# Seven gathers between the layers, 32 copies of each quad of rows, five row buffers

## The chip, the cores and the metric

The kernel runs on one core of a Trainium2 chip. The metric is device time in microseconds (us) of one execution. Engines are called as in the profile: PE (TensorE, matmuls; PEld its weight loads), DVE (VectorE), ACT (ScalarE), POOL (GpSimd) and SP (SyncE, which here only issues transfers).

## What is computed

A recommendation model: 39 embedding rows of 16 numbers for each of 1024 samples, three layers of a compressed interaction network, and a small closing network.

```python
e = stack([tbl_f[ids[:, f]] for f in range(39)], axis=1)      # 1024 x 39 x 16
x0 = xk = e
for idx, (W, b) in enumerate(three_layers):                   # W: 39 x fk x 128
    z = relu(einsum('bhd,bkd,hks->bsd', x0, xk, W) + b)
    xk, kept = z[:, :64], z[:, 64:]                           # the last layer keeps all of z
    direct.append(kept)
h = concatenate([sum(concatenate(direct, 1), -1), dense_ctx], 1)
y = relu(relu(h @ W_top1 + b_top1) @ W_top2 + b_top2) @ W_top3
```

## The kernel before, in words

The batch is cut into 32 tiles of 32 samples; a tile's field is then a row of 512 numbers (32 samples x 16). All 32 tiles go through the same stages, which overlap between neighbouring tiles.

**Rows of a tile.** POOL gathers the table rows with ten indirect transfers a tile (`gather`, line 335, the transfer at line 343) into `gathered`, which holds four tiles: those of tiles 0 to 3 stand at the start of the program, those of tile k + 4 stand in tile k, one behind each of POOL's nine subtractions and one more at the tile's end (lines 361 to 369). SP then writes them to a scratch in HBM (`store`, line 215), repeats them there (`repeat`, line 222), and writes many copies of every quad of four rows to a second scratch, `x0c` (`copy`, line 242). From the first scratch `sides` (line 258) loads what layer 0 needs, `left_sb` and `right_sb`; from the copies `spread` (line 270) fetches a quad at a time, so that each of the 128 partitions holds it. A fetch fills one of six buffers (`QUAD_RING`) of `x0_rows`, and five fetches make a tile.

**Layouts of the copies.** `LAYOUTS` (line 30) gives five layouts of `x0c`, one for each group of seven tiles. Each has the number of copies, the distance between copies, that between quads, and the length of a row: tiles 0 to 6 have 16 copies that stand 11,264 numbers apart, tiles 7 to 13 have 16 copies without gaps, tiles 14 to 20 have 32 copies without gaps, tiles 21 to 27 have 16 copies of single rows, fetched in four parts, and tiles 28 to 31 have 32 copies with gaps. A fetch of 16 copies reads each copy for eight partitions, one of 32 copies for four.

**Layers 1 and 2.** In each, ten pairs of products (DVE, line 536) go from `x0_rows` and the layer's input in `z_ps` into `kept` or `passing_ps`. A pair of kind W is multiplied by whole weights (line 406). A pair of kind P or D is split in two: ACT rounds it to `high` (line 623), and `low` is what is left, taken by POOL for P (line 354) and by DVE for D (line 546); PE contracts the two parts (lines 414, 415 and 428), `low` three pairs behind. `KINDS` gives POOL the pairs 0, 2, 4, 6 of layer 1 and 1, 3, 5, 7, 9 of layer 2.

**Between the layers.** DVE multiplies the sides for the tile after next (`pair_products`, line 556), once ACT has put the left rows into `spare_ps` (`take_left`, line 612, which waits for `sides`), and adds up the results of the tile before (lines 566 and 569). PE runs layer 0 of the next tile (line 385) and ACT takes layer 1's result (line 626). At the tiles 8, 16 and 24 the closing network runs on a batch of tiles that has ended, between the pairs of layer 2 (PE, into `spare_ps`); the last batches come at tile 31 and behind it.

**SP's order in tile k** (lines 318 to 327): the first fetch of tile k + 1, the sides of tile k + 2, `store`, `repeat` and `copy` of tile k + 3, then the other four fetches of tile k + 1. A fetch waits until the products that used its buffer have been made.

## Time and profile before

| | |
|---|---|
| median of 3 runs | 1424.59 us (1423.49 to 1425.73) |
| the profiled execution: its own time | 1425.34 us |
| its span in the trace | 1423.5 us |
| PE busy | 1285.5 us, 90% of the span |
| DVE busy | 1120.5 us, 79% |
| POOL busy | 999.5 us, 70% |
| ACT busy | 676.9 us, 48% |
| HBM read, written | 277.79 MB, 38.47 MB |

The span is shorter than the execution's own time by 1.8 us, which lie around the program. Shares of busy time are means over the whole run; a tile's own stretch is read from the timeline, from the first product of its layer 1 to that of the next tile.

### The profile page before, as it was taken

How to read it: one execution, taken by the hardware profiler on the slowest of the kernel's cores; microseconds unless marked ns; L12 is line 12 of the kernel's file. 1: busy time of each engine (PE TensorE's matmuls, PEld its weight loads, DVE VectorE, ACT ScalarE, POOL GpSimd, SP SyncE). 2: the span in 40 equal slices, each digit the busy share in tenths (PEclk: the TensorE clock that was granted, in tenths of full speed). 3: DMA queues.
4: the chain of work that ended last, by engine and by line, in shares of the span. 5: the costliest groups of instructions: out<-in, count | busy, mean ns of one | idle time of the engine just before them, and what ended most of it. 6: DMA issues, size and time to landing. Idle time of an engine off the chain costs nothing.

```text
span 1423.5 us, 12756 instructions
## 1 busy us (share of the span) xinstructions
PE 1285.5 (90%) x4188; PEld 787.1 (55%) x4188; DVE 1120.5 (79%) x964; ACT 676.9 (48%) x774; POOL 999.5 (70%) x612
## 2 busy tenths in 40 slices
PE   0739999999999999999999999999999999999998
PEld 0416555555555655565655565565555656556656
DVE  1538889878886988898987698988888698889882
ACT  1215554544454544555454455454544555445552
POOL 6808877767884777877776687777777677765652
PEclk9969999999999999999999999999999999999998
DMA  7978988777888588987656466667777777755310
GB/s 218 193 212 217 219 186 207 196 198 199 219 214 190 146 199 218 222 242 255 248 208 216 136 236 222 221 171 195 208 197 204 210 210 216 244 203 195 137 75 1
DMA packets 97539, 281.29 MB, mean 198 GB/s; under 512 B 13359, under 2 KB 23343, under 8 KB 78464
## 3 DMA queue, kind: packets, MB, share of 16 engines
q1 hardware_dynamic: 87232, 277.82, 68.1%
q0 software_dynamic: 10240, 2.64, 1.8%
q8 instruction: 33, 0.54, 0.2%
q14 instruction: 34, 0.28, 0.1%
HBM read 277.79 MB, written 38.47 MB: 222 GB/s over the span
## 4 chain that ended last, share of the span: by engine, by line
PE 28%; POOL 24%; issue 16%; DMA 14%; DVE 13%; ACT 3%; SPq 2%; ACTq 0%; DVEq 0%; POOLq 0%
POOL low L354 16%; DMA right_sb<-x0t 11%; POOL gathered L343 8%; DVE kept L536 6%; PE z_ps L414 6%; PE z_ps L406 6%; PE z_ps L428 5%; PE z_ps L415 5%; PE z_ps L385 3%; DVE low L546 2%; DVE passing_ps L536 2%; DMA x0t<-gathered 2%; ACT high L623 2%; PE spare_ps L460 1%; DVE right_sb L556 1%
## 5 line engine op out<-in xcount | busy, mean ns | idle before, releaser
L354 POOL TENSOR_TENSOR low<-kept,high 128x1024 fp32r<-128x1024 f32 x288 | 691.1, 2402 | 344.5 <-ACT high L623 311.4
L536 DVE TENSOR_TENSOR kept<-x_rows,z_ps 128x1024 f32<-128x1024 f32 x448 | 534.8, 1211 | 81.1 <-ACT z_ps L626 53.9
L623 ACT ACTIVATE high<-kept 128x1024 fp32r<-128x1024 f32 x288 | 305.1, 1059 | 303.9 <-DVE kept L536 200.3
L414 PE MATMUL z_ps<-high,w_high 128*128 128x512 f32 x960 | 420.2, 438 | 26.4 <-ACT high L623 26.2
L428 PE MATMUL z_ps<-low,w_high 128*128 128x512 f32 x960 | 363.2, 458 | 43.2 <-POOL low L354 43.2
L415 PE MATMUL z_ps<-high,w_low 128*128 128x512 f32 x960 | 390.2, 406 | 0.0
L343 POOL DMA_INDIRECT gathered<-in_table,index_sb x320 | 308.2, 963 | 63.8 <-issue 50.4
L546 DVE TENSOR_TENSOR low<-passing_ps,high 128x1024 fp32r<-128x1024 f32 x192 | 234.0, 1219 | 113.4 <-PE z_ps L428 65.6
L406 PE MATMUL z_ps<-kept,w_whole 128*128 128x512 f32 (+1 forms) x640 | 308.7, 600 | 15.1 <-DVE kept L536 15.1
L428 PEld LDWEIGHTS z_ps<-low,w_high 128*128 128x128 f32 x960 | 180.0, 195 | 174.6 <-issue 92.5
L414 PEld LDWEIGHTS z_ps<-high,w_high 128*128 128x128 f32 x960 | 188.8, 197 | 126.1 <-ACT high L623 53.9
L385 PE MATMUL z_ps<-right_sb,w_sb 120*128 120x512 f32 (+1 forms) x448 | 202.2, 603 | 48.3 <-DVE right_sb L556 48.3
L536 DVE TENSOR_TENSOR passing_ps<-x_rows,z_ps 128x1024 f32<-128x1024 f32 x192 | 234.5, 1221 | 0.0
L415 PEld LDWEIGHTS z_ps<-high,w_low 128*128 128x128 f32 x960 | 188.8, 197 | 42.9 <-issue 7.2
L623 ACT ACTIVATE high<-passing_ps 128x1024 fp32r<-128x1024 f32 x192 | 196.8, 1025 | 26.0 <-PE z_ps L428 9.5
L406 PEld LDWEIGHTS z_ps<-kept,w_whole 128*128 128x128 f32 (+1 forms) x640 | 118.3, 189 | 127.8 <-issue 114.0
L556 DVE TENSOR_TENSOR right_sb<-right_sb,spare_ps 120x2048 f32<-120x2048 f32 x64 | 126.3, 2015 | 76.9 <-ACT spare_ps L612 76.9
L626 ACT ACTIVATE z_ps<-z_ps,columns_sb 64x512 f32<-64x512 f32 x128 | 83.2, 650 | 192.5 <-PE z_ps L428 189.6
L385 PEld LDWEIGHTS z_ps<-right_sb,w_sb 120*128 120x128 f32 (+1 forms) x448 | 86.5, 194 | 146.1 <-issue 132.9
L612 ACT ACTIVATE spare_ps<-left_sb 120x512 f32<-120x512 f32 x32 | 19.1, 596 | 129.0 <-DMA right_sb<-x0t 129.0
L626 ACT ACTIVATE direct<-z_ps,columns_sb 64x512 f32<-64x512 f32 (+1 forms) x96 | 65.3, 680 | 15.5 <-PE z_ps L385 10.7
L626 ACT ACTIVATE hidden<-spare_ps,columns_sb 128x256 f32<-128x256 f32 (+2 forms) x30 | 11.3, 428 | 57.6 <-PE spare_ps L451 37.3
(22 smaller groups left out, 151.2 us busy)
## 6 DMA issues: line engine op xcount, KB each, us to landing
x_rows<-x0c SPq DMA_DIRECT2D x125, 1024.0 KB, 7.5
right_sb<-x0t SPq DMA_DIRECT2D x32, 1792.0 KB
x_rows<-x0c SPq DMA_DIRECT2D x140, 256.0 KB, 5.9
x0c<-x0t SPq DMA_DIRECT2D x22, 640.0 KB
x0c<-x0t SPq DMA_DIRECT2D x28, 320.0 KB
left_sb<-x0t SPq DMA_DIRECT2D x96, 80.0 KB
x0t<-x0t SPq DMA_DIRECT2D x32, 234.0 KB, 3.0
gathered<-in_table,index_sb POOLq DMA_INDIRECT x320, 6.0
```

The source lines that it names most:

```text
L343: nc.gpsimd.indirect_dma_start(out=gathered[:, n, g, :], out_offset=None, in_=table, in_offset=bass.IndirectOffsetOnAxis(ap=index_sb[:, at ...
L354: nc.gpsimd.tensor_tensor(low_of(k, la, j), product_of(k, la, j), high_of(k, la, j).bitcast(f32), ALU.subtract).then_inc(s_low_gpsimd[la], 1)
L385: last = nc.tensor.matmul(z, w0_sb[0:rows, c, :], right_sb[0:rows, k % 2, c, :], start=(c == 0), stop=(c == SPREAD - 1))
L406: last = nc.tensor.matmul(z, w_whole[la][0:p, 2 * i + n, :], product_of(k, la, j)[0:p, n, :], start=(j == 0 and n == 0), stop=(ends and n ...
L414: nc.tensor.matmul(z, w_high[la][0:p, 2 * i + n, :], moving, start=(j == 0 and n == 0), stop=False)
L415: last = nc.tensor.matmul(z, w_low[la][0:p, 2 * i + n, :], moving, start=False, stop=False)
L428: last = nc.tensor.matmul(z, w_high[la][0:p, 2 * i + n, :], low_of(k, la, j)[0:p, n, :], start=False, stop=(ends and n == 1))
L536: nc.vector.tensor_tensor(product_of(k, la, j), rows, xk, ALU.mult).then_inc(s_prod[la], 1)
L546: nc.vector.tensor_tensor(low_of(k, la, j), product_of(k, la, j), high_of(k, la, j).bitcast(f32), ALU.subtract).then_inc(s_low_vector[la], 1)
L556: nc.vector.tensor_tensor(right, right, spare_ps[0:PAIR_ROWS, :, :].broadcast_to([PAIR_ROWS, b - a, COLS]), ALU.mult).then_inc(s_prod[0], 1)
L623: nc.scalar.activation(high_of(k, la, j), product_of(k, la, j), ACT.Copy).then_inc(s_high[la], 1)
L626: nc.scalar.activation(dst, src, ACT.Relu, bias=bias).then_inc(done, 1)
```

## The change

Three things are changed.

- The gathers of tile k + 4 stand elsewhere on POOL: seven behind the last subtraction of layer 1 and one each behind those of the pairs 1, 3 and 5 of layer 2 (`GATHERS_BEHIND`).
- All tiles have the layout of tiles 14 to 20: 32 copies of each quad, without gaps. Writing them takes two transfers a tile of 640 KB each, and a quad is fetched by one transfer.
- `x0_rows` has five buffers in place of six. The first fetch of the next tile stands with the other four, behind `copy`, and waits for the first two pairs of this tile's layer 2.

```diff
--- before.py
+++ after.py
@@ -20,27 +20,19 @@
 L0_TAIL = (BLOCKS - 1) * OWN_ROWS
 REPEATS = 3
 PAIR_PIECES = (0, 4)
+COPIES = 32
 SCRATCH_ROWS = OWN_ROWS + REPEATS * FIELDS
 CHUNKS = 20
 PAIRS = CHUNKS // 2
 QUAD = 4
 QUADS = CHUNKS // QUAD
-QUAD_RING = 6
-QUAD_COLS = QUAD * COLS
-LAYOUTS = [
-    (16, 5 * QUAD_COLS + 1024, QUAD_COLS, COLS),
-    (16, QUAD_COLS, 16 * QUAD_COLS, COLS),
-    (32, QUAD_COLS, 32 * QUAD_COLS, COLS),
-    (16, CHUNKS * (COLS + 128), QUAD * (COLS + 128), COLS + 128),
-    (32, 5 * QUAD_COLS + 128, QUAD_COLS, COLS),
-]
-GROUP = -(-TILES // len(LAYOUTS))
-COPY_SPACE = 32 * (5 * QUAD_COLS + 1024)
+QUAD_RING = 5
 GATHER = 128
 GATHERS = OWN_ROWS * SAMPLES // GATHER
 GATHERED_RING = 4
 
 KINDS = {1: "PDPDPDPWWW", 2: "WPDPWPDPDP"}
+GATHERS_BEHIND = {1: {6: 7}, 2: {1: 1, 3: 1, 5: 1}}
 LAG = 3
 VECTOR_LAG = 2
 ALL = [(la, j) for la in (1, 2) for j in range(PAIRS)]
@@ -136,7 +128,7 @@
 
         x0t = nc.dram_tensor("x0t", (TILES, SCRATCH_ROWS * SAMPLES, DIM), f32, kind="Internal").ap()
 
-        x0c = nc.dram_tensor("x0c", (TILES, COPY_SPACE), f32, kind="Internal").ap()
+        x0c = nc.dram_tensor("x0c", (TILES, QUADS, COPIES, QUAD * COLS), f32, kind="Internal").ap()
 
         s_ids = sem("ids_loaded")
         s_index = sem("index_ready")
@@ -204,9 +196,6 @@
         stage = kept[:, :, :, :].rearrange("p r n c -> p (r n c)")
         split_stage = {1: stage[:, 0:2 * n_split[1] * SIZE], 2: stage[:, 2 * n_split[1] * SIZE:2 * (n_split[1] + n_split[2]) * SIZE]}
 
-        def spread_done(at):
-            return 16 * sum(1 if LAYOUTS[n // QUADS // GROUP][3] == COLS else QUAD for n in range(at % QUAD_RING, at + 1, QUAD_RING))
-
         block = ctx.enter_context(nc.Block())
 
 
@@ -227,33 +216,13 @@
                 sp.dma_start(bass.AP(after.tensor, after.offset, [[piece, 16], [FIELDS * COLS, REPEATS], [1, piece]]),
                              bass.AP(once.tensor, once.offset, [[piece, 16], [0, REPEATS], [1, piece]])).then_inc(s_repeated, 16)
 
-            def copies_of(k, first, end, q, outer):
-
-                copies, pitch, quad, row = LAYOUTS[k // GROUP]
-                at = x0c[k, first * pitch + q * quad:COPY_SPACE]
-                return bass.AP(at.tensor, at.offset, [[pitch, end - first], outer, [1, QUAD_COLS]])
-
-            def copy_parts(k):
-                return 2 if LAYOUTS[k // GROUP][3] == COLS else 2 * QUADS
-
-            def copied(k):
-                return 16 * sum(copy_parts(n) for n in range(k % 4, k + 1, 4))
-
             def copy(k):
 
-                copies, pitch, quad, row = LAYOUTS[k // GROUP]
-                half = copies // 2
+                half = COPIES // 2
                 for a in range(2):
-                    if row == COLS:
-                        start = rows_of(k, QUAD * a, SCRATCH_ROWS)
-                        quads = bass.AP(start.tensor, start.offset, [[0, half], [2 * QUAD_COLS, QUADS], [1, QUAD_COLS]])
-                        sp.dma_start(copies_of(k, half * a, half * (a + 1), 0, [quad, QUADS]), quads).then_inc(s_copied[k % 4], 16)
-                    else:
-                        for q in range(QUADS):
-                            at = x0c[k, half * a * pitch + q * quad:COPY_SPACE]
-                            start = rows_of(k, QUAD * (2 * q + a), SCRATCH_ROWS)
-                            rows = bass.AP(start.tensor, start.offset, [[0, half], [COLS, QUAD], [1, COLS]])
-                            sp.dma_start(bass.AP(at.tensor, at.offset, [[pitch, half], [row, QUAD], [1, COLS]]), rows).then_inc(s_copied[k % 4], 16)
+                    start = rows_of(k, QUAD * a, SCRATCH_ROWS)
+                    quads = bass.AP(start.tensor, start.offset, [[0, half], [2 * QUAD * COLS, QUADS], [1, QUAD * COLS]])
+                    sp.dma_start(x0c[k, :, half * a:half * (a + 1), :].rearrange("q n c -> n q c"), quads).then_inc(s_copied[k % 4], 16)
 
             def sides(k):
 
@@ -275,16 +244,11 @@
                 if tile >= 0:
                     sp.wait_ge(s_prod[2], PAIRS * tile + 2 * quad + 2)
                 if q == 0:
-                    sp.wait_ge(s_copied[k % 4], copied(k))
-                copies, pitch, quad, row = LAYOUTS[k // GROUP]
+                    sp.wait_ge(s_copied[k % 4], 2 * 16 * (k // 4 + 1))
+                copies = x0c[k, q, :, :].unsqueeze(1)
                 r = (QUADS * k + q) % QUAD_RING
-                if row == COLS:
-                    sp.dma_start(x0_rows[:, r, :, :].rearrange("p c s -> p (c s)"),
-                                 copies_of(k, 0, copies, q, [0, 128 // copies])).then_inc(s_x0[r], 16)
-                else:
-                    for i in range(QUAD):
-                        at = x0c[k, q * quad + i * row:COPY_SPACE]
-                        sp.dma_start(x0_rows[:, r, i, :], bass.AP(at.tensor, at.offset, [[pitch, copies], [0, 128 // copies], [1, COLS]])).then_inc(s_x0[r], 16)
+                sp.dma_start(x0_rows[:, r, :, :].rearrange("p c s -> p (c s)"),
+                             copies.broadcast_to([COPIES, 128 // COPIES, QUAD * COLS])).then_inc(s_x0[r], 16)
 
             sp.dma_start(index_sb[:, :], ids).then_inc(s_ids, 16)
             sp.dma_start(base_sb[:, :], base).then_inc(s_ids, 16)
@@ -316,14 +280,13 @@
                 if k == 1:
                     sides(1)
             for k in range(TILES):
-                spread(k + 1, 0)
                 if k + 2 < TILES:
                     sides(k + 2)
                 if k + 3 < TILES:
                     store(k + 3)
                     repeat(k + 3)
                     copy(k + 3)
-                for q in range(1, QUADS):
+                for q in range(QUADS):
                     spread(k + 1, q)
             sp.wait_ge(s_yr, len(BATCHES))
             sp.dma_start(out.rearrange("b one -> one b"), y_sb[:, :]).then_inc(s_stored, 16)
@@ -363,10 +326,9 @@
                 for la in (1, 2):
                     for j in of_kind(la, "P"):
                         subtract(k, la, j)
-                        gather(k + 4, g)
-                        g += 1
-                for g in range(g, GATHERS):
-                    gather(k + 4, g)
+                        for _ in range(GATHERS_BEHIND[la].get(j, 0)):
+                            gather(k + 4, g)
+                            g += 1
 
 
         @block.tensor
@@ -516,7 +478,7 @@
 
                 at = QUADS * k + j // 2
                 if la == 1 and j % 2 == 0:
-                    dve.wait_ge(s_x0[at % QUAD_RING], spread_done(at))
+                    dve.wait_ge(s_x0[at % QUAD_RING], 16 * (at // QUAD_RING + 1))
                 if j == 0:
                     dve.wait_ge(s_z[la - 1], 3 * k + 3 if la == 1 else 3 * k + 2)
                 if KINDS[la][j] == "D":
```

POOL, from the pair 7 of layer 2 on into the next tile (`low` is a subtraction; `high1` and `high2` tell of which layer, `rows_written_to_scratch` marks the first gather of a tile). Before:

```order
L354 TENSOR_TENSOR low<-kept,high 128x1024 [waits contract_steps2,high2_ready]
L343 DMA gathered<-in_table,index_sb 128x16 x2
L354 TENSOR_TENSOR low<-kept,high 128x1024 [waits contract_steps2,high1_ready]
L343 DMA gathered<-in_table,index_sb 128x16 [waits rows_written_to_scratch]
L354 TENSOR_TENSOR low<-kept,high 128x1024 [waits contract_steps2,high1_ready]
L343 DMA gathered<-in_table,index_sb 128x16
L354 TENSOR_TENSOR low<-kept,high 128x1024 [waits contract_steps1,high1_ready]
L343 DMA gathered<-in_table,index_sb 128x16
L354 TENSOR_TENSOR low<-kept,high 128x1024 [waits contract_steps1,high1_ready]
L343 DMA gathered<-in_table,index_sb 128x16
```

In the changed kernel, where the lines 354 and 343 are 317 and 306, from the same pair on:

```order
L317 TENSOR_TENSOR low<-kept,high 128x1024 [waits contract_steps2,high2_ready] x2
L317 TENSOR_TENSOR low<-kept,high 128x1024 [waits contract_steps2,high1_ready] x2
L317 TENSOR_TENSOR low<-kept,high 128x1024 [waits contract_steps1,high1_ready] x2
L306 DMA gathered<-in_table,index_sb 128x16 [waits rows_written_to_scratch]
L306 DMA gathered<-in_table,index_sb 128x16 x6
L317 TENSOR_TENSOR low<-kept,high 128x1024 [waits contract_steps1,high2_ready]
L306 DMA gathered<-in_table,index_sb 128x16
L317 TENSOR_TENSOR low<-kept,high 128x1024 [waits contract_steps1,high2_ready]
L306 DMA gathered<-in_table,index_sb 128x16
L317 TENSOR_TENSOR low<-kept,high 128x1024 [waits contract_steps1,high2_ready]
L306 DMA gathered<-in_table,index_sb 128x16
```

Six subtractions now follow one another, the last two of layer 2 and the four of layer 1; then come seven gathers, and three more between the subtractions of layer 2.

SP, from the sides of one tile to those of the next (`x_rows` is the buffer of the fetches, line 282). Before:

```order
L268 DMA right_sb<-x0t 128x7x512
L219 DMA x0t<-gathered 128x160 [waits rows_gathered1]
L227 DMA x0t<-x0t 16x3x1248 [waits rows_written_to_scratch]
L250 DMA x0c<-x0t 8x5x2048 x2
L282 DMA x_rows<-x0c 128x1x2048 [waits products2_ready] x4
L282 DMA x_rows<-x0c 128x1x2048 [waits row_copies_written0,products2_ready]
L265 DMA left_sb<-x0t 40x512 [waits contract_steps0,rows_repeated]
```

In the changed kernel, with the fetches at line 250:

```order
L250 DMA x_rows<-x0c 128x1x2048 [waits products2_ready] x4
L234 DMA left_sb<-x0t 40x512 [waits contract_steps0,rows_repeated]
L234 DMA left_sb<-x0t 40x512 x2
L237 DMA right_sb<-x0t 128x7x512
L208 DMA x0t<-gathered 128x160 [waits rows_gathered0]
L216 DMA x0t<-x0t 16x3x1248 [waits rows_written_to_scratch]
L225 DMA x0c<-x0t 16x5x2048 x2
L250 DMA x_rows<-x0c 128x1x2048 [waits row_copies_written2,products2_ready]
```

Four fetches and then the next tile's first one stand ahead of the sides before; now five fetches of one tile do. `copy` has 16 copies a transfer in place of eight here.

## Rows read from the trace of the kernel before

**Rows 1.** Timeline, DVE: first product of tiles 1, 16 to 19, 29, 30 (start us, us, work).

```profile
116.21 1.21 DVE L536 TENSOR_TENSOR kept<-x_rows,z_ps 128x1024 f32<-128x1024 f32 x1
...
743.47 1.21 DVE L536 TENSOR_TENSOR kept<-x_rows,z_ps 128x1024 f32<-128x1024 f32 x1
...
795.58 1.21 DVE L536 TENSOR_TENSOR kept<-x_rows,z_ps 128x1024 f32<-128x1024 f32 x1
...
833.48 1.21 DVE L536 TENSOR_TENSOR kept<-x_rows,z_ps 128x1024 f32<-128x1024 f32 x1
...
873.95 1.21 DVE L536 TENSOR_TENSOR kept<-x_rows,z_ps 128x1024 f32<-128x1024 f32 x1
...
1286.23 1.21 DVE L536 TENSOR_TENSOR kept<-x_rows,z_ps 128x1024 f32<-128x1024 f32 x1
...
1322.89 1.21 DVE L536 TENSOR_TENSOR kept<-x_rows,z_ps 128x1024 f32<-128x1024 f32 x1
```

**Rows 2.** Timeline, POOL, layer 1 of tile 18: subtract, gather, subtract.

```profile
840.75 2.39 POOL L354 TENSOR_TENSOR low<-kept,high 128x1024 fp32r<-128x1024 f32 x1
843.30 0.96 POOL L343 DMA_INDIRECT gathered<-in_table,index_sb  x1 [0.16 <-issue]
844.28 2.39 POOL L354 TENSOR_TENSOR low<-kept,high 128x1024 fp32r<-128x1024 f32 x1
```

**Rows 3.** Timeline, PE, tile 18 ([idle before, who ended it]).

```profile
843.20 0.73 PE L428 MATMUL z_ps<-low,w_high 128*128 128x512 f32 x2 [1.44 <-POOL low L354]
```

**Rows 4.** Stretches of tiles 18 and 29 (PEclk is the granted clock's share).

```profile
core 0: us, PE busy (x) PEld busy (x) DVE busy (x) ACT busy (x) POOL busy (x), PEclk, DMA share, GB/s
841.00:848.00 7.00, 5.12 (x15) 3.42 (x14) 4.65 (x5) 3.76 (x5) 6.64 (x5) 0.76 0.42 134
848.00:874.00 26.00, 26.00 (x83) 15.28 (x83) 22.75 (x21) 12.68 (x15) 17.82 (x11) 1.00 0.53 190
1286.00:1323.00 37.00, 37.00 (x127) 23.17 (x126) 35.05 (x32) 20.63 (x23) 21.71 (x10) 1.00 0.56 195
```

**Rows 5.** Timeline, POOL, tile 29, which has no gathers.

```profile
1287.42 7.15 POOL L354 TENSOR_TENSOR low<-kept,high 128x1024 fp32r<-128x1024 f32 x3 [1.24 <-PE z_ps L428]
...
1311.14 2.38 POOL L354 TENSOR_TENSOR low<-kept,high 128x1024 fp32r<-128x1024 f32 x1 [10.88 <-ACT high L623]
```

**Rows 6.** Stretches in which DMA does little but fetches (last: DMA share, GB/s).

```profile
36.00:56.00 20.00, 12.60 (x25) 6.89 (x26) 10.86 (x9) 6.33 (x8) 15.12 (x17) 0.83 1.03 219
824.00:836.00 12.00, 12.00 (x48) 8.54 (x47) 11.60 (x11) 8.37 (x10) 11.31 (x9) 1.00 0.99 382
```

**Rows 7.** DMA issues, tiles 9 to 12 (KB each, median us to landing).

```profile
x_rows<-x0c SPq DMA_DIRECT2D x20, 1024.0 KB, 11.0
```

**Rows 8.** DMA issues, tiles 15 to 20.

```profile
x_rows<-x0c SPq DMA_DIRECT2D x25, 1024.0 KB, 5.2
```

**Rows 9.** Waits, whole run (us in total, times, longest).

```profile
ACT spare_ps L612 <- DMA right_sb<-x0t: 129.0, 21, 17.7
```

**Rows 10.** Timeline, ACT, tile 29: the left rows are taken.

```profile
1297.49 0.58 ACT L612 ACTIVATE spare_ps<-left_sb 120x512 f32<-120x512 f32 x1
```

**Rows 11.** Timeline, SP's DMA queue: fetches for tile 19.

```profile
861.08 8.43 SPq L282 DMA_DIRECT2D x_rows<-x0c  x4
```

**Rows 12.** Timeline, SP's DMA queue, start of the run.

```profile
45.47 2.96 SPq L219 DMA_DIRECT2D x0t<-gathered  x1
65.11 0.60 SPq L227 DMA_DIRECT2D x0t<-x0t  x1
```

**Rows 13.** Timeline, ACT, start of the run.

```profile
97.00 0.60 ACT L612 ACTIVATE spare_ps<-left_sb 120x512 f32<-120x512 f32 x1 [17.70 <-DMA right_sb<-x0t]
```

**Rows 14.** Timeline, POOL, gathers at the start of the run.

```profile
15.74 0.95 POOL L343 DMA_INDIRECT gathered<-in_table,index_sb  x1 [0.30 <-issue]
16.99 1.95 POOL L343 DMA_INDIRECT gathered<-in_table,index_sb  x1 [0.30 <-issue]
```

**Rows 15.** Timeline, DVE, beside those gathers.

```profile
16.10 4.22 DVE L588 TENSOR_TENSOR w_low<-kept,w_high 128x1792 fp32r<-128x1792 f32 x2 [5.47 <-ACT w_high L710]
```

**Rows 16.** Stretch of tile 16, PE on the closing network's tile alone.

```profile
743.00:796.00 53.00, 10.29 (x40) 1.00 0.57 201
```

## The prediction

> **What bounds the kernel now.** I first cut the run into tiles, by the timeline of DVE: a tile reaches from the first product of its layer 1 to that of the next [rows 1]. Tile 18 takes 873.95 - 833.48 = 40.47 us. Tile 29 takes 1322.89 - 1286.23 = 36.66 us, with the same products, subtractions and matmuls. Gathers are for four tiles ahead, so the tiles 28 to 31 have none; that is what tells the two apart, and the 3.81 us between them are the prize.
>
> The timeline of POOL shows how. In layer 1 of tile 18 a subtraction starts at 840.75, a gather at 843.30, the next subtraction at 844.28 [rows 2]: 3.53 us from one to the next, of which the gather takes about 1.1. Tile 29 has three subtractions in 7.15 us, 2.38 each [rows 5]. PE needs the results: at 843.20 it has stood idle until a subtraction of POOL ended, 1.44 us in that one wait [rows 3]. The stretch around it, 841 to 848, has PE busy for 5.12 of 7 us and a granted clock of 0.76, so part of it ran at 1.2 GHz after the idle time; then, from 848 to 874, PE is busy for 26 of 26 us at full clock, 2.4 GHz. In tile 29 it is busy for 37 of 37 us, at full clock [rows 4]. So tile 29 is bound by PE, and tile 18 by POOL for one stretch in layer 1 and by PE for the rest. Layer 2 has gathers in tile 18 too, and PE does not wait there.
>
> The third reading is of the transfers. At the start of the run, where the fetches read 16 copies, the DMA engines are full (share 1.03) and move 219 GB/s; beside tile 18, whose successor has 32 copies, they are as full (0.99) and move 382 GB/s [rows 6]. A fetch of 1024 KB lands 11.0 us after its issue in tiles 9 to 12 and 5.2 us after it in tiles 15 to 20 [rows 7, 8]. The slow fetches push back the sides behind them: ACT waits for those 21 times, 129.0 us in all [rows 9].
>
> **The change part by part.** *Gathers.* None is added or removed; ten a tile move. Six subtractions now follow one another, as in tile 29, and layer 1 should lose POOL's wait. Seven gathers fall between the layers. In tile 29 POOL is idle there for 10.88 us [rows 5]. Gathers in a row start 1.25 us apart [rows 14], so seven take 1.1 + 6 x 1.25 = 8.6 us: they fit, with 2.3 us to spare. The three in layer 2 stand where three stood in tile 18, beside which PE did not wait [rows 4], and two subtractions without a gather follow. So I take the period of a tile as 36.66 us. Its bounds are those two rows: no lower than 36.66, since PE is full; no higher than 40.47 by gathers that cost what they cost now.
>
> A rule of the Trainium skill speaks against this. First the row: two gathers took 1.95 and 1.90 us in place of 0.95 while DVE ran the two subtractions that make `w_low` [rows 14, 15]. The GPSIMD Engine Reference (1. Specifications) says that GpSimd shares its SBUF interfaces with VectorE, and is held up by instructions of VectorE that have two SBUF inputs. The `w_low` subtraction has two, `kept` and `w_high`, and the trace agrees. By that rule the seven gathers lose nothing, because the instructions of DVE between the layers have one input in PSUM (`spare_ps`, `z_ps`, `passing_ps`) or are sums over one tile. If they were held all the same, that is a rival below.
>
> *Layout and copies.* From tile 0 on the fetches are those of tiles 14 to 20, 5.2 us in place of 11. A tile then moves five fetches of 1024 KB, 2032 KB of sides, 1280 KB of copies and 0.4 MB besides, together about 9 MB; at 382 GB/s that is 24 us of the 36.66. `copy` writes 640 KB more in the tiles with 16 copies: 1.7 us of DMA, behind the sides and far ahead of the next fetches, hence at nothing; without that cover it would move the next fetch, whose spare time comes now.
>
> *Five buffers and SP's order.* The first fetch for tile 19 that waits for products is issued at 861.08 [rows 11], 12.9 us ahead of the first product of tile 19 [rows 1]. That is now the point for the first quad; the others keep their distance, since products of layer 2 and of layer 1 follow at the same pace. Landing takes 5.2 us [rows 8], so 7 us are to spare and I cost it at nothing. `copy` and `store` now stand ahead of the first fetch, but `store` finds its gathers landed: the tenth is issued in layer 2, before the sides, in place of layer 1 of the next tile. The sides keep their place behind the last fetch, with the same queue ahead of them. In tile 29 ACT takes the left rows 11.3 us into the tile without a wait [rows 10, 1], and DVE needs them 3 us later, so sides that land within 14 us cost nothing. Late next would be PE itself.
>
> *The sum.* From the start of tile 1 to that of tile 29 it is 1286.23 - 116.21 = 1170.0 us for 28 tiles [rows 1], the tiles 8, 16 and 24 among them. Ordinary tiles become 25 x 36.66 = 916.5. A tile with the closing network takes 795.58 - 743.47 = 52.1 us now; it can fall no lower than 36.66 plus PE's 10.29 us on that network [rows 16], 47.0, and I take 49.1, for its layer 1 had no slow clock to win back and saves 3.0 of the 3.8. Three make 147.3. Together 1063.8, so **-106.2 us**.
>
> *The start.* `store` of tile 1 is issued at 45.47 and landed at 65.11, where the next transfer follows it [rows 12]: 19.6 us behind five fetches at 219 GB/s. At 382 GB/s five fetches take 13.7 in place of 23.9 us, so it comes 10.2 us earlier, less 1.7 for the larger copy of tile 0. The same holds once more for the first fetch of tile 1, which no longer stands ahead of the sides of tile 2: 1 MB, 4.8 us. Those sides hold ACT until 97.00 [rows 13], and DVE and tile 0's layer 2 behind it. 10.2 + 4.8 - 1.7 = 13.3, less another 1.3 for the copies of tiles 1 and 2: **-12 us**. Bounds: +2, if only the larger copies tell, and -18, if sides and stores are no longer held at all.
>
> The profiled execution took 1425.3 us in all, so 1425.3 - 106.2 - 12 = 1307.1. The median of the runs is 0.75 lower; I predict 1306 us. Own range of this case: 1294 (the start at -18 and the three tiles at 47.0) to 1325 (the start at +2 and 0.2 us a tile).
>
> **The rivals.**
> - *The shorter tile crowds its transfers.* The sides then land later than 14 us, or a fetch does not land in time, and a tile stays 0.7 to 1.4 us above 36.66: 1306 + 27 x 0.7 to 1.4, 1325 to 1344 us. For it: 24 us of transfers in 36.66, at three times of the tile. Against: tile 18's fetches and sides keep the same distances. Chance 0.14.
> - *POOL is only the first to be late in layer 1.* Then PE still waits there for ACT or DVE, and half the prize is left: 25 x 1.9 less saved, 1354 us. Against it stands tile 29, with the same ACT and DVE. Chance 0.05.
> - *The gathers are held by DVE.* At 2.25 us from one to the next seven take 15.6 us, 4.7 more than the idle 10.88, and each of the three in layer 2 adds 1 us: the first product of the next tile comes some 5 us later and the tile takes 41.7 us. 25 x 41.7 + 3 x 52.1 is 28.8 more than 1170.0; with the start's -12 that is 1441 us, and as much less as fewer of them are held, down to about no change. It decides from 1.6 us a gather on, where seven fill the idle time. Against: gathers take 0.96 us beside DVE's layers [rows 2]. Chance 0.03.
> - *Slower: 32 copies don't fetch faster in the other tiles.* This is the case in which the change does not do what it says. If place, not the number of copies, made the 382 GB/s, 9 MB at 219 GB/s are 41 us of DMA a tile; with a landing time of 11 to 15 us the five buffers' 12.9 us are used up, which is the point from which it decides, and products wait 2 us or so: 43.5 us a tile against (1170.0 - 3 x 52.1) / 25 = 40.5 now, 25 x 3.0 = 75, 1500 us. The Trainium skill, DMA: Bandwidth & Descriptors (Latency and other measured facts), speaks for it: there rows at a large power of two's distance read slowly, and a few KiB of padding cure it. The trace differs: the padded copies of the start are the slow ones, the unpadded 32 the fast [rows 6]. Chance 0.04.
>
> **How the numbers follow.** The forecast has 0.74. Measurements of this kernel tell 0.2% (3 us) from no change. Forecast and the first two rivals are faster, 0.93; the held gathers split between no change, 0.01, and slower, 0.02; with the slow fetches slower has 0.06. The range takes in the forecast's own and the first rival, 1294 to 1344; what lies above it, the other three, has 0.12.
>
> **What would show it.** Right: tiles of 36.7 us all through; PE busy for over 96% of the span, with no wait for POOL's `low` in layer 1 and full granted clock from tile 2 on; a row of gathers 1.25 us apart that ends before POOL's wait for layer 2; fetches that land in 5 to 6 us everywhere; hardly a wait of ACT for the sides; tile 1 at about 104 us. Wrong: gathers of near 2 us, fetches over 10 us, ACT's wait for the sides still there, or tiles near 40 us.

## The result, and the profile after

The changed kernel takes 1309.14 us (median of 4 runs, 1308.08 to 1310.51), the kernel before 1425.16 us (4 runs beside them, 1423.49 to 1426.41): the ratio is 0.9187, with a 95% interval of 0.9171 to 0.9203. The prediction was 1306 us, with a range of 1294 to 1344. The profiled execution took 1309.73 us, its span is 1307.9.

The page's first part for the changed kernel (busy time, share of the span, instructions) and, from its second part, the row of the granted clock in 40 slices:

```profile
PE 1238.1 (95%) x4188; PEld 771.6 (59%) x4188; DVE 1117.2 (85%) x964; ACT 675.0 (52%) x774; POOL 996.0 (76%) x612
...
PEclk9879999999999999999999999999999999999998
```

PE does the same 4188 matmuls in 47 us less busy time (1285.5 before), since the stretches at 1.2 GHz are gone from the middle of the run. The answer to [rows 1], the timeline of DVE (start, duration, engine, line, operation; "idle before" in brackets where there was any), with the first products of the tiles 1, 18, 19 and 29:

```profile
103.77 1.21 DVE L498 TENSOR_TENSOR kept<-x_rows,z_ps 128x1024 f32<-128x1024 f32 x1
...
752.80 1.21 DVE L498 TENSOR_TENSOR kept<-x_rows,z_ps 128x1024 f32<-128x1024 f32 x1
...
789.47 1.21 DVE L498 TENSOR_TENSOR kept<-x_rows,z_ps 128x1024 f32<-128x1024 f32 x1
...
1168.99 1.21 DVE L498 TENSOR_TENSOR kept<-x_rows,z_ps 128x1024 f32<-128x1024 f32 x1
```

Tile 18 takes 789.47 - 752.80 = 36.67 us, where it took 40.47. The span fell by 1423.5 - 1307.9 = 115.6 us, and these rows say where: tile 1 starts 12.4 us earlier (103.77 for 116.21); from there to tile 29 it is 1065.2 us for 1170.0, 104.8 less; from tile 29 to the end it is 138.9 for 137.3, 1.6 more.

The timeline of POOL in tile 18, the answer to [rows 2]:

```profile
751.67 9.52 POOL L317 TENSOR_TENSOR low<-kept,high 128x1024 fp32r<-128x1024 f32 x4
761.69 2.42 POOL L317 TENSOR_TENSOR low<-kept,high 128x1024 fp32r<-128x1024 f32 x1 [0.50 <-PE z_ps L390]
764.44 2.40 POOL L317 TENSOR_TENSOR low<-kept,high 128x1024 fp32r<-128x1024 f32 x1 [0.33 <-PE z_ps L390]
766.98 0.96 POOL L306 DMA_INDIRECT gathered<-in_table,index_sb  x1
768.24 0.94 POOL L306 DMA_INDIRECT gathered<-in_table,index_sb  x1 [0.30 <-PE z_ps L390]
...
774.48 0.94 POOL L306 DMA_INDIRECT gathered<-in_table,index_sb  x1 [0.30 <-issue]
777.73 2.37 POOL L317 TENSOR_TENSOR low<-kept,high 128x1024 fp32r<-128x1024 f32 x1 [2.31 <-ACT high L585]
```

The first row is four subtractions in one go: those of the pairs 7 and 9 of tile 17's layer 2, and of the pairs 0 and 2 of tile 18. Then POOL waits for PE, twice; in the kernel before PE waited for POOL in this layer [rows 3]. The seven gathers start 1.25 us apart and leave 2.31 us of idle time ahead of layer 2.

The busy time of each engine, the granted clock and the DMA in two stretches of that tile (columns: stretch and length, busy us and instructions of PE, PEld, DVE, ACT and POOL, clock, DMA share, GB/s), for [rows 4]:

```profile
753.00:760.00 7.00, 7.00 (x29) 4.83 (x28) 7.00 (x7) 4.47 (x5) 7.00 (x4) 1.00 0.93 338
760.00:790.00 30.00, 30.00 (x99) 18.32 (x100) 28.04 (x25) 16.14 (x19) 24.38 (x17) 1.00 0.65 228
```

PE is full, at full clock. The transfers keep up too: the page's sixth part (KB each, us from issue to landing) and two rows of the waits (engine, operand and line <- what it waited for: us, times, the longest), for [rows 7 to 9] and [rows 3]:

```profile
x_rows<-x0c SPq DMA_DIRECT2D x160, 1024.0 KB, 5.4
```

```profile
ACT spare_ps L574 <- DMA right_sb<-x0t: 40.5, 4, 19.4
...
PE z_ps L390 <- POOL low L317: 0.4, 1, 0.4
```

All 160 fetches land in a median of 5.4 us, and ACT waits for the sides 4 times, where it did 21 times: three times at the start of the run, and once for 0.7 us in tile 8.

### The profile page after: what moved, and what is told of

Read it like the earlier page. It is cut to its first block, busy times and chain, and to the rows that moved or that the text cites. A ratio compares the mean times of both kernels' runs of the same rounds, so it can differ in the third digit from the quotient of the medians.

```text
span 1307.9 us, 12596 instructions
## 1 busy us (share of the span) xinstructions
PE 1238.1 (95%) x4188; PEld 771.6 (59%) x4188; DVE 1117.2 (85%) x964; ACT 675.0 (52%) x774; POOL 996.0 (76%) x612
## 4 chain that ended last, share of the span: by engine, by line
PE 91%; DMA 4%; SPq 1%; ACT 1%; issue 1%; POOL 1%; DVE 0%; ACTq 0%; DVEq 0%
PE z_ps L368 21%; PE z_ps L376 18%; PE z_ps L390 18%; PE z_ps L377 16%; PE z_ps L347 14%; DMA x0t<-gathered 2%; PE spare_ps L422 1%; PE spare_ps L413 1%; PE spare_ps L411 1%; DMA right_sb<-x0t 1%; POOL gathered L306 1%; PE spare_ps L412 1%; ACT high L585 1%; DMA x0c<-x0t 1%; DMA x0t<-x0t 1%
## 5 line engine op out<-in xcount | busy, mean ns | idle before, releaser
L376 PE MATMUL z_ps<-high,w_high 128*128 128x512 f32 x960 | 404.8, 422 | 9.7 <-ACT high L585 9.7
L377 PE MATMUL z_ps<-high,w_low 128*128 128x512 f32 x960 | 378.9, 395 | 0.0
L390 PE MATMUL z_ps<-low,w_high 128*128 128x512 f32 x960 | 350.0, 443 | 0.4 <-POOL low L317 0.4
L390 PEld LDWEIGHTS z_ps<-low,w_high 128*128 128x128 f32 x960 | 175.5, 188 | 119.6 <-issue 86.8
L376 PEld LDWEIGHTS z_ps<-high,w_high 128*128 128x128 f32 x960 | 181.9, 189 | 91.7 <-issue 29.4
L377 PEld LDWEIGHTS z_ps<-high,w_low 128*128 128x128 f32 x960 | 182.0, 190 | 42.3 <-issue 7.7
L585 ACT ACTIVATE high<-passing_ps 128x1024 fp32r<-128x1024 f32 x192 | 196.6, 1024 | 11.7
L588 ACT ACTIVATE hidden<-spare_ps,columns_sb 128x256 f32<-128x256 f32 (+2 forms) x30 | 11.3, 428 | 59.3 <-PE spare_ps L413 38.9
L574 ACT ACTIVATE spare_ps<-left_sb 120x512 f32<-120x512 f32 x32 | 18.7, 585 | 40.5 <-DMA right_sb<-x0t 40.5
```

Of the source, the lines that this page charges most:

```text
L376: nc.tensor.matmul(z, w_high[la][0:p, 2 * i + n, :], moving, start=(j == 0 and n == 0), stop=False)
L377: last = nc.tensor.matmul(z, w_low[la][0:p, 2 * i + n, :], moving, start=False, stop=False)
L390: last = nc.tensor.matmul(z, w_high[la][0:p, 2 * i + n, :], low_of(k, la, j)[0:p, n, :], start=False, stop=(ends and n == 1))
L585: nc.scalar.activation(high_of(k, la, j), product_of(k, la, j), ACT.Copy).then_inc(s_high[la], 1)
L588: nc.scalar.activation(dst, src, ACT.Relu, bias=bias).then_inc(done, 1)
```

## The experiments

The prediction named two causes, the gathers in layer 1 and the slow fetches that push back the sides. The first three runs take the change apart, each part alone on the kernel before.

**Gathers alone.**

```diff
+GATHERS_BEHIND = {1: {6: 7}, 2: {1: 1, 3: 1, 5: 1}}
...
-                        gather(k + 4, g)
-                        g += 1
-                for g in range(g, GATHERS):
-                    gather(k + 4, g)
+                        for _ in range(GATHERS_BEHIND[la].get(j, 0)):
+                            gather(k + 4, g)
+                            g += 1
```

> Only the gathers move; five layouts, six buffers and SP's order stay. My theory (POOL binds layer 1 everywhere, but in the tiles with 16 copies late sides hold the stage between the layers in its place): tiles 15 to 20 fall to 36.7 us, tiles 22 to 28 to 37 to 39, tiles 2 to 13 stay at 40.5 to 41.5, because their sides land 20 us into the tile; about 1385 us (1370 to 1400). Rival (the gathers are all there is): 25 tiles at 36.7, about 1320 us. Rival (the layout is what counts): 1415 to 1425 us.

Measured: 1378.03 us, ratio 0.9657 (0.9628 to 0.9687). Leaving out the tiles with the closing network and those behind them, the tiles 14 to 20 take 36.7 us, and so do the tiles 22 to 28, for which I had 37 to 39. The tiles 1 to 12 take 40.7 to 42.4: layer 1 is as short there (14.8 us of products), and the gap between the layers is 11.3 to 12.5 us, against 6.6 in the tiles 14 to 20. The waits of this run:

```profile
ACT spare_ps L612 <- DMA right_sb<-x0t: 197.8, 22, 20.1
```

That is 69 us more than before [rows 9]. What PE no longer loses to POOL in those tiles, it loses to the sides.

**Copies alone.**

```diff
-LAYOUTS = [
...
-]
+LAYOUTS = [(32, QUAD_COLS, 32 * QUAD_COLS, COLS)] * 5
```

> Only the layout changes: 32 copies without gaps for all tiles; gathers, six buffers and SP's order stay. My theory: fetches land in about 5 us and sides in 10 us everywhere, the start gains about 8 us, and tiles stay at 39.7 to 40.5 us, bound by POOL in layer 1: about 1400 us (1393 to 1408). Rival (the layout is what counts): 1320 us. Rival (the place of the copies, not their number, made them fast): tiles 2 to 13 keep fetches of 11 us and the time is 1420 us or more.

Measured: 1400.14 us, ratio 0.9827 (0.9797 to 0.9856). Tile 1 starts at 104.2 us, as with the whole change, and the fetches land in 5.2 us, but most tiles up to 28 take 39.6 to 40.5 us. Its waits have POOL's where the run before had the sides':

```profile
ACT high L617 <- POOL low L348: 136.2, 78, 3.7
...
PE z_ps L422 <- POOL low L348: 36.1, 26, 2.0
```

**The ring and SP's order alone.**

```diff
-QUAD_RING = 6
+QUAD_RING = 5
...
-                spread(k + 1, 0)
...
-                for q in range(1, QUADS):
+                for q in range(QUADS):
```

> Only the buffers and SP's order change: five buffers, all five fetches behind copy; gathers and layouts stay. My theory: the tiles with 16 copies lose, since a fetch issued 12.9 us ahead lands in 11 to 15 us: tiles 2 to 13 take 41 to 43 us, the others stay; the start gains some 4 us from the fetch that no longer stands ahead of the sides of tile 2; 1420 to 1445 us. Rival (the number of buffers is at nothing in every layout): 1418 to 1424 us.

Measured: 1422.9 us, ratio 0.9975 (0.9962 to 0.9989), a little faster. My theory that the tiles with 16 copies lose by it missed: from the start of tile 2 to that of tile 14 it is 504.5 us, against 504.6 before. Tile 1 starts 2.5 us earlier (113.75 for 116.21). By their ratios the parts gain 49, 25 and 4 us by themselves: 78 of the 116. The rest appears only where both waits go.

**Two parts at a time.** The first of these leaves out the copies (the edits of the first and third run together, on the kernel before), the second leaves out the ring (those of the first and second).

> The changed kernel with the five old layouts: gathers moved and five buffers. My theory (with 16 copies the sides and the fifth fetch land too late for a tile of 36.7 us): tiles 2 to 13 at 41 us or more, tiles 15 to 20 at 36.7, tiles 22 to 27 at 37 to 39; 1375 to 1395 us, as with the gathers alone less 3 us at the start. Rival (once POOL is out of the way, five buffers hurt where fetches are slow): tiles 2 to 13 over 42.5 us and over 1395 us.

> The changed kernel with six buffers and the old order of the fetches: gathers moved and 32 copies everywhere. My theory (five buffers cost and bring nothing but the start): tiles of 36.7 us; 1309 us, up to 5 more at the start, so 1306 to 1316. Rival (the later fetches relieve the sides): tiles of 37 us or more, 1320 us and up. Rival (five buffers cost something): under 1304 us.

Measured: 1374.90 us without the copies, ratio 0.9647 (0.9629 to 0.9665); 1312.49 us with six buffers, 0.9204 (0.9180 to 0.9228). So the copies are worth 66 us once the gathers have moved, and 25 before that. The five buffers' 3.3 us are no more than the intervals leave open. The profiles speak for about that much, all of it at the start: tile 1 starts 2.8 us later with six (106.58), and the tiles take 36.66 us in both. But one profile's start is known to a few us only: in the five runs below that have the changed kernel's copies and order of transfers, tile 1 starts at 101.6 to 104.2 us.

**Number of copies or place.** The changed kernel with half as many copies, without gaps as well:

```diff
-COPIES = 32
+COPIES = 16
```

> The changed kernel with 16 copies of each quad, without gaps, for all tiles. My theory (the number of copies sets the pace of the fetches, wherever they lie): every tile like those of tiles 7 to 13 before, fetches over 7 us and sides that land 20 us into the tile, tiles of 41 us; 1415 to 1450 us. Rival (the place or the gaps made the early tiles slow): 1309 to 1330 us.

Measured: 1431.08 us, ratio 1.0044 (1.0021 to 1.0066): all that the change brings is gone. Its fetches and its waits:

```profile
x_rows<-x0c SPq DMA_DIRECT2D x160, 1024.0 KB, 11.4
```

```profile
ACT spare_ps L574 <- DMA right_sb<-x0t: 276.0, 29, 20.6
DVE kept L498 <- DMA x_rows<-x0c: 56.9, 47, 2.5
```

Nothing but the number of copies differs from the changed kernel, and a fetch takes 11.4 in place of 5.4 us. Now ACT waits for the sides in nearly every tile, and DVE for rows: the mechanism of the prediction's last rival, at 39.8 to 42.3 us for an ordinary tile up to 29, rather than the 43.5 that it had. Why 16 copies are read more slowly stays open; other numbers were not tried.

The number is not all that counts. The run without the copies still has the five layouts, and in these stretches of it the DMA engines are full: with 16 copies with gaps, 16 without, 32 without, and 16 of single rows fetched in four parts (the last two figures are the DMA share and the GB/s):

```profile
272.00:280.00 8.00, 7.63 (x31) 5.13 (x29) 8.00 (x8) 5.32 (x6) 7.66 (x6) 1.00 1.01 219
445.00:453.00 8.00, 7.74 (x33) 6.05 (x34) 2.35 (x2) 3.10 (x6) 3.91 (x3) 1.00 1.00 218
804.00:812.00 8.00, 8.00 (x28) 4.93 (x27) 8.00 (x8) 7.29 (x9) 7.67 (x5) 1.00 1.00 372
990.00:998.00 8.00, 8.00 (x33) 5.87 (x32) 8.00 (x8) 7.11 (x8) 7.65 (x5) 1.00 1.04 277
```

The gaps make no difference, the number does, and 16 copies of single rows lie in between. They are fast enough: the ordinary tiles 22 to 27 take 36.7 to 37.7 us in that run, where those up to 13 take 40.7 to 41.9.

**Which of the moved gathers cost the time.** The prediction blamed those between layer 1's subtractions. One of them put back, in the changed kernel:

```diff
-GATHERS_BEHIND = {1: {6: 7}, 2: {1: 1, 3: 1, 5: 1}}
+GATHERS_BEHIND = {1: {2: 1, 6: 6}, 2: {1: 1, 3: 1, 5: 1}}
```

> The changed kernel with one of the seven gathers put back between the subtractions of layer 1, behind pair 2. My theory (POOL's subtractions in layer 1 follow one another with less than 1 us of idle time, 0.50 and 0.33 us before the last two): a gather of 1.1 us costs 0.2 to 1.1 us a tile, 1314 to 1340 us. Rival (PE has spare time for one): 1309 us within 3. Rival (any idle time of PE brings back the slow clock): 3 us a tile, 1390 us.

Measured: 1308.63 us, ratio 0.9181 (0.9159 to 0.9203): nothing lost, my theory missed. So the next two runs put back either all three of layer 1, or the three that stood behind the pairs 7 and 9 of layer 2 and at the tile's end:

```diff
-GATHERS_BEHIND = {1: {6: 7}, 2: {1: 1, 3: 1, 5: 1}}
+GATHERS_BEHIND = {1: {0: 1, 2: 1, 4: 1, 6: 4}, 2: {1: 1, 3: 1, 5: 1}}
```

> The changed kernel with one gather behind each of POOL's pairs 0, 2 and 4 of layer 1, as before, and four in place of seven behind the last; none stands behind pairs 7 and 9 of layer 2. Theory 1 (the loss of 3.8 us a tile came from the three gathers behind pairs 7 and 9, which delay POOL's first subtraction of the next tile: before, tile 28 took 40.46 us with those three alone, since there were no gathers left for tile 28 itself): nothing is lost here that counts, 1309 to 1320 us. Theory 2 (POOL's run from layer 2 into the next layer 1 is one chain with about 3 us to spare, and each gather in it takes 1.1 wherever it stands: six cost 3.8, three cost 0.4): about 1321 us (1312 to 1335), and the same in the run last_three. Theory 3 (the gathers of layer 1 are what makes PE wait): 28 tiles of 40 us, about 1400 us.

```diff
-GATHERS_BEHIND = {1: {6: 7}, 2: {1: 1, 3: 1, 5: 1}}
+GATHERS_BEHIND = {1: {6: 4}, 2: {1: 1, 3: 1, 5: 1, 7: 1, 9: 2}}
```

> The changed kernel with one gather behind pair 7 and two behind pair 9 of layer 2, as before, and four in place of seven behind the last pair of layer 1. Theory 1 (these three carry the loss): tiles of 40.4 us, 1309 + 28 x 3.8 = about 1415 us (1390 to 1420). Theory 2 (one chain, about 3 us to spare, the place doesn't matter): about 1321 us (1312 to 1335), as in layer1_four. Theory 3 (the gathers of layer 1): 1309 to 1315 us.

Measured: 1309.19 us with those of layer 1, ratio 0.9184 (0.9163 to 0.9205); 1390.11 us with the last three, 0.9749 (0.9726 to 0.9772), with tiles of 38.9 to 40.5 us. POOL's timeline where layer 2 of tile 17 meets layer 1 of tile 18, first with those of layer 1:

```profile
749.33 0.95 POOL L306 DMA_INDIRECT gathered<-in_table,index_sb  x1 [0.16 <-issue]
750.29 7.15 POOL L317 TENSOR_TENSOR low<-kept,high 128x1024 fp32r<-128x1024 f32 x3
757.60 0.96 POOL L306 DMA_INDIRECT gathered<-in_table,index_sb  x1 [0.16 <-issue]
758.58 2.42 POOL L317 TENSOR_TENSOR low<-kept,high 128x1024 fp32r<-128x1024 f32 x1
```

and with the last three:

```profile
799.15 2.43 POOL L317 TENSOR_TENSOR low<-kept,high 128x1024 fp32r<-128x1024 f32 x1
801.75 0.96 POOL L306 DMA_INDIRECT gathered<-in_table,index_sb  x1 [0.16 <-issue]
802.72 2.44 POOL L317 TENSOR_TENSOR low<-kept,high 128x1024 fp32r<-128x1024 f32 x1
805.31 0.95 POOL L306 DMA_INDIRECT gathered<-in_table,index_sb  x1 [0.16 <-issue]
806.57 0.94 POOL L306 DMA_INDIRECT gathered<-in_table,index_sb  x1 [0.30 <-issue]
807.54 7.05 POOL L317 TENSOR_TENSOR low<-kept,high 128x1024 fp32r<-128x1024 f32 x3
```

In the first the row of three is the pairs 7, 9 and 0; pair 0 has ended at 757.4, 6.0 us behind the tile's start at 751.43. In the second pair 0 is the first of the row at 807.54; it has ended at 809.9, 9.6 us behind the tile's start at 800.29, and PE waits for just that. PE's timeline and the stretch behind it in this second run:

```profile
809.97 0.83 PE L390 MATMUL z_ps<-low,w_high 128*128 128x512 f32 x2 [1.40 <-POOL low L317]
811.14 0.80 PE L376 MATMUL z_ps<-high,w_high 128*128 128x512 f32 x1 [0.34 <-ACT high L585]
```

```profile
809.00:816.00 7.00, 5.69 (x18) 4.22 (x19) 4.54 (x5) 3.99 (x5) 6.01 (x4) 0.76 0.28 87
```

So pair 0 has 9.6 - 1.4 - 6.0 = 2.2 us to spare, and three gathers at about 1.2 us use up more than that. Theory 1 is borne out, with 1390 us at the low end of its range. This tile loses 40.09 - 36.67 = 3.4 us: 1.7 as idle time, and the other half because part of the stretch behind it runs at 1.2 GHz (a granted clock of 0.76 over 7 us gives up 1.7 us). The subtraction at 840.75 of [rows 2] is the same pair 0, ending 9.7 us behind its tile's start, and the wait of [rows 3] ends with it. Tile 28 of the kernel before, which has no gathers of its own, has the same wait, 9.7 us behind its start at 1245.77:

```profile
1255.47 0.73 PE L428 MATMUL z_ps<-low,w_high 128*128 128x512 f32 x2 [1.42 <-POOL low L354]
```

One thing stays open. In the run with the last three, POOL was last idle ahead of the first subtraction of layer 2 (5.64 us, up to 788.54), so the gathers behind the pairs 1, 3 and 5 stand in the same unbroken row of work ahead of pair 0. Moving those in place of the last three may have served as well; that by itself was not tried.

**All ten between the layers.** `GATHERS_BEHIND` gets ten behind pair 6 of layer 1 and none in layer 2.

```diff
+GATHERS_BEHIND = {1: {6: 10}, 2: {}}
```

> The changed kernel with all ten gathers between the layers. Seven leave 2.3 us of idle time on POOL; ten take 3.75 us more, so the first subtraction of layer 2 comes 1.4 us later, and no gather follows in layer 2. My theory (PE uses that subtraction's result some 4 us after it is ready now): 1309 us within 3. Rival (POOL's idle time is the limit): 1.4 us a tile, 1345 to 1350 us.

Measured: 1309.76 us, ratio 0.9189 (0.9170 to 0.9208), as expected: the layer 2 subtraction behind them starts some 1.5 us later in the tile, and the tiles stay at 36.66 us.

**Are gathers held by DVE?** At the start of the run, two gathers took double their time or more beside DVE's `w_low`, and in the changed kernel a third took 1.66 us beside another such instruction. This run adds such an instruction to every tile of the changed kernel:

```diff
+                w0 = w0_sb[:, :, :].rearrange("p c s -> p (c s)")
+                nc.vector.tensor_tensor(spare_sb[:, :], w0, w0, ALU.add)
                 if k > 0:
                     sums(k - 1)
```

> The changed kernel with one more DVE instruction in every tile, behind the two products of the pairs: an addition whose two inputs both stand in SBUF (the weights of the first layer to themselves, 120 x 896, into a tile that nothing reads). That sum is an added operation; the output is as before. Theory (a gather is held while DVE reads two inputs from SBUF, as the three of tile 0 that took 1.66, 1.89 and 2.37 us): the gather or two beside the addition take 1.7 to 2.2 us in place of 0.95, all others 0.94 to 0.97; DVE has 15% to spare and POOL waits 2.31 us behind its gathers, so the time stays 1309 +- 3 us. Rival (those three were slow for another reason, the start's full DMA engines): all gathers stay at 0.94 to 0.97.

Measured: 1309.73 us, ratio 0.9179 (0.9159 to 0.9200). POOL and DVE in tile 18 of this run, from their timelines:

```profile
771.19 0.94 POOL L307 DMA_INDIRECT gathered<-in_table,index_sb  x1 [0.31 <-issue]
772.44 1.29 POOL L307 DMA_INDIRECT gathered<-in_table,index_sb  x1 [0.30 <-issue]
774.03 0.94 POOL L307 DMA_INDIRECT gathered<-in_table,index_sb  x1 [0.30 <-issue]
```

```profile
771.83 1.08 DVE L561 TENSOR_TENSOR spare_sb<-w_sb 120x896 f32<-120x896 f32 x1
```

In each of the 27 tiles from 1 to 27 one gather takes 1.07 to 1.31 us; every other one behind tile 0 stays at 0.97 or less. The addition ends at 772.91, 0.47 us into the gather at 772.44, and that one is 0.35 us longer; the gather at 771.19 lies under the addition with its last 0.30 us and loses nothing. The hold is real, but 0.35 us where I expected 0.75 or more; the addition covers only 0.47 us of the gather.

**The start in another order.** From the changed kernel, SP issues the rows of tiles 1 and 2 and the sides of both ahead of their copies, and the closing network's weights last:

```diff
-            sp.dma_start(top1_sb[0:HALF, 0, :], w_top1[HALF:SIZE, :]).then_inc(s_top, 16)
...
             for k in (1, 2):
                 store(k)
                 repeat(k)
-                copy(k)
-                if k == 1:
-                    sides(1)
+            sides(1)
+            sides(2)
+            copy(1)
+            copy(2)
+            sp.dma_start(top1_sb[0:HALF, 0, :], w_top1[HALF:SIZE, :]).then_inc(s_top, 16)
...
             for k in range(TILES):
-                if k + 2 < TILES:
+                if 0 < k < TILES - 2:
                     sides(k + 2)
```

> The changed kernel with SP's start in another order: store and repeat of tiles 1 and 2, then the sides of tiles 1 and 2, then the two copies, then the closing network's weights, which stood ahead of them; nothing else is changed. Theory (ACT's left rows of tile 2, at 84.40 with 14.22 us of waiting for a transfer, set the first tile's end, and those sides are behind 4 MB that nobody needs yet): tile 1 starts at about 89 in place of 103.8, and the time is about 1294.5 us (1291 to 1300). Rival (the start is bound by the fetches of tile 0 and by the chain gather, store, repeat, sides of tile 1, which the order moves little): 1302 to 1309 us. If the later copies make the fetches of tile 1 late: over 1309 us.

Measured: 1299.55 us (1298.28 to 1300.14, 5 runs), ratio 0.9112 (0.9095 to 0.9129): faster than both kernels, with an interval that lies below that of the changed kernel. ACT takes the left rows of tile 2 at 70.22 in place of 84.40 us. DVE's first product of tile 1:

```profile
92.36 1.22 DVE L499 TENSOR_TENSOR kept<-x_rows,z_ps 128x1024 f32<-128x1024 f32 x1 [2.85 <-DMA x_rows<-x0c]
```

That is 11.4 us earlier than with the change alone, and 3 us later than the theory had it, and what DVE waits for there is a fetch of tile 1. Tile 1 then takes 38.5 us, with a clock of 0.91 in it, and by the medians 9.6 us of gain are left.

## Why the prediction was right, point by point

- **Tiles of 36.66 us, bound by PE.** Right: the ordinary tiles from 1 on take 36.65 to 36.67 us, but for the three behind the closing network's. The rival that a shorter tile crowds its transfers fell: sides land 9 to 12 us behind their issue in the steady tiles, and fetches in 5.4.
- **The place of POOL's delay** was read wrongly, though the wait and its size were right. I put it on the 3.53 us from one subtraction of layer 1 to the next [rows 2], and took it that having gathers tells tile 18 from tile 29. The rows already spoke against it: PE's wait ends at 843.20 [rows 3], and the gather of [rows 2] begins at 843.30. And tile 28 has no gathers, yet took 40.46 us. Three gathers in layer 1 cost nothing (1309.19 us); the three behind the pairs 7 and 9 of the layer before delay pair 0, and they alone bring back 81 us. The forecast came out because the change moved both groups. Beside layer 2 itself PE does not wait, as [rows 4] said, so its last gathers looked free; POOL took their time into the next layer.
- **Three tiles with the closing network** at 49.1: measured 49.14 to 49.18. The tile behind each takes 37.08 to 37.10, which I had at 36.66; these 0.42 x 3 = 1.3 us are nearly all of the 1.4 us between 1063.8 and 1065.2.
- **The start at -12:** measured 103.77 - 116.21 = -12.4, with terms off that nearly cancel. That it agrees within 0.4 us is in part luck, as tile 1's start differs by 2.6 us between runs with the same start. SP's timeline at the start of the changed kernel, with `store` of tile 0 and of tile 1, and the next transfer, which follows when the latter has landed:

```profile
20.36 0.33 SPq L208 DMA_DIRECT2D x0t<-gathered  x1
...
42.49 1.65 SPq L208 DMA_DIRECT2D x0t<-gathered  x1
55.41 0.59 SPq L216 DMA_DIRECT2D x0t<-x0t  x1
```

  `store` of tile 1 has landed 9.7 us earlier (65.11 before), where I had 10.2 - 1.7 = 8.5, although `store` of tile 0 was issued 2.3 us later (18.07 before). The reason for the latter is in the next section, with the gathers. ACT took the left rows of tile 2 at 84.40, 12.6 us earlier than in [rows 13]; the forecast's 1.3 us for the copies of tiles 1 and 2 are not to be seen in that.
- **Layout and copies.** Right, and the run with 16 copies shows it by itself. The Trainium skill, DMA: Bandwidth & Descriptors (Latency and other measured facts), has copies between HBM tensors slow where rows stand a large power of two apart (2 to 8 MiB), and padding as the cure. No run here shows that: the copies without gaps stand 8 KiB apart, 16 as well as 32, and differ by 11.4 against 5.4 us, and gaps change nothing (219 and 218 GB/s). In this kernel the number of copies decides, and for 16 of them also whether single rows are fetched.
- **Five buffers** at nothing in the ordinary tiles: right, they take 36.66 us with five and with six. In the start term I had 4.8 us for the fetch that no longer stands ahead of the sides; the three pairs of profiles that differ in it put it at 2.5 to 2.8.
- **The end,** which I took as unchanged, is 1.6 us longer; the next section says where 1.1 of it lies, and the runs do not tie that to the change.
- **PE busy for over 96%:** 95% in the page. Tile 0 starts at 50.9 us, some 4% of the span with little work for PE, which I left out of that share.

## What to carry to other kernels

Where an engine is waited for, follow its own rows back past the layer's border to the last point at which it was idle: what it did since then is the cause, and the work that stands right beside the wait may be innocent. Where two waits can end the same stretch, removing one alone moves the time to the other (49 and 25 us here, 113 together), so count them together and test the pair. And the order of the transfers at the start deserves a reading of its own: one here was worth 10 us.

## What the runs showed of the hardware that I had not expected

- **The same idle time, with and without a fall of the clock.** In tile 31 PE is idle for 2.76 us in both kernels, and of the two only the changed one then runs at 1.2 GHz for a while. PE's rows there, of the changed kernel and of the kernel before:

```profile
1265.05 2.36 PE L368 MATMUL z_ps<-kept,w_whole 128*128 128x512 f32 x4 [2.76 <-DVE kept L498]
```

```profile
1382.26 1.95 PE L406 MATMUL z_ps<-kept,w_whole 128*128 128x512 f32 x4 [2.76 <-DVE kept L536]
```

  and the 7 us around them, of the one and of the other:

```profile
1264.00:1271.00 7.00, 5.95 (x16) 3.80 (x16) 7.00 (x7) 3.50 (x4) 3.79 (x2) 0.76 0.00 0
```

```profile
1381.00:1388.00 7.00, 5.57 (x19) 3.12 (x19) 7.00 (x7) 3.72 (x4) 3.59 (x2) 1.00 0.00 0
```

  The granted clock is 0.76 against 1.00. From the first product of tile 31 to the end of PE's next wait in it, it is 45.52 us with the change alone, 44.43 in the kernel before, and 44.45 with the new start, where the clock stays at 1.00 too. All 14 profiles have this idle time. In 11 of them the clock falls; in the kernel before, with the new start and with the gathers of layer 1 put back it does not. So the change alone does not decide it, and what does stays open.
- **A gather is held while DVE reads two inputs from SBUF.** The tenth gather of tile 0 began ahead of `w_low` in the kernel before and took 0.95 us [rows 14, 15]. Now the fifth takes 1.66 us, beside an addition of DVE that reads `w_sb` and `x0_rows`, and the tenth begins 0.5 us after `w_low`:

```profile
16.52 2.37 POOL L306 DMA_INDIRECT gathered<-in_table,index_sb  x1 [0.30 <-issue]
```

  It takes 2.37 us, and `store` of tile 0 waits for it. The rule of the GPSIMD Engine Reference (1. Specifications) in the Trainium skill, which the prediction weighed, agrees with these rows and with the added instruction's 1.29 us; with one input in PSUM, DVE holds no gather (0.94 to 0.97 us).
- **Half as many copies, slower fetches:** 11.4 against 5.4 us for a fetch of 1024 KB, at equal size and the same number of transfers, and about 219 against 372 GB/s where the DMA engines are full.
